# Splitting 682 hidden units into six nearly equal tiles instead of five of 128 and one of 42

### What does this kernel compute?

```python
HID = int(DIM * 4 * 2 / 3)          # 682, with DIM = 256
...
h = shift_token(x)
mu = h.mean(-1, keepdims=True)
var = h.var(-1, keepdims=True)
h = (h - mu) / jnp.sqrt(var + 1e-05) * lg + lb
h = h @ w1 + b1                     # 256 -> 2 * 682
a, g = jnp.split(h, 2, axis=-1)
h = a * jax.nn.gelu(g, approximate=False)
x = x + h @ w2 + b2                 # 682 -> 256
```

### What does the change do?

The tile height is HB = 114, the number of units divided by the number of tiles and rounded up, and the last tile has 682 - 5 * 114 = 112. The number of tiles stays 6. The loads of `w2` and `b1` follow the same split, and a memset of the last tile of `w2` at the start goes away.

```diff
     HT = (HID + P - 1) // P
-    HREST = HID - (HT - 1) * P
+    HB = (HID + HT - 1) // HT
+    HREST = HID - (HT - 1) * HB
...
-                e.dma_start(w2[:, 0:HT - 1, :], w2_in[l, 0:(HT - 1) * P, :].rearrange("(k p) n -> p k n", p=P)).then_inc(s_lw[3], 16)
-                e.dma_start(w2[0:HREST, HT - 1, :], w2_in[l, (HT - 1) * P:HID, :]).then_inc(s_lw[3], 16)
+                e.dma_start(w2[0:HB, 0:HT - 1, :], w2_in[l, 0:(HT - 1) * HB, :].rearrange("(k p) n -> p k n", p=HB)).then_inc(s_lw[3], 16)
+                e.dma_start(w2[0:HREST, HT - 1, :], w2_in[l, (HT - 1) * HB:HID, :]).then_inc(s_lw[3], 16)
...
-            e.memset(w2[:, HT - 1, :], 0.0)
...
                     for m in range(HT):
-                        r = P if m < HT - 1 else HREST
+                        r = HB if m < HT - 1 else HREST
                         for half, done in ((1, s_g), (0, s_a)):
...
                             for k in range(KD):
-                                ins = e.matmul(b[0:r, :], w1[:, k, half * HID + m * P:half * HID + m * P + r], hT[:, k, :],
+                                ins = e.matmul(b[0:r, :], w1[:, k, half * HID + m * HB:half * HID + m * HB + r], hT[:, k, :],
                                                start=(k == 0), stop=(k == KD - 1))
...
                     for t in range(NT):
                         for m in range(HT):
-                            r = P if m < HT - 1 else HREST
+                            r = HB if m < HT - 1 else HREST
```

More of the change, by code:

```diff
@@ L321, in _ @@
                 for half in range(2):
-                    c(b1[:, l, half, 0:HT - 1],
-                      b1_in[l, half * HID:half * HID + (HT - 1) * P].rearrange("(m p) -> p m", p=P), thin=True)
+                    c(b1[0:HB, l, half, 0:HT - 1],
+                      b1_in[l, half * HID:half * HID + (HT - 1) * HB].rearrange("(m p) -> p m", p=HB), thin=True)
                     c(b1[0:HREST, l, half, HT - 1:HT],
-                      b1_in[l, half * HID + (HT - 1) * P:(half + 1) * HID].rearrange("(p m) -> p m", m=1), thin=True)
+                      b1_in[l, half * HID + (HT - 1) * HB:(half + 1) * HID].rearrange("(p m) -> p m", m=1), thin=True)
             for l, w in enumerate((w1, w1_other)):
@@ L694, in _ @@
             e.wait_ge(s_b1p, 1)
-            for rows, ms in ((P, slice(0, HT - 1)), (HREST, slice(HT - 1, HT))):
+            for rows, ms in ((HB, slice(0, HT - 1)), (HREST, slice(HT - 1, HT))):
                 e.tensor_tensor(b1[0:rows, :, :, ms], b1[0:rows, :, :, ms],
@@ L964, in _ @@
                     for m in range(HT):
-                        r = P if m < HT - 1 else HREST
+                        r = HB if m < HT - 1 else HREST
                         c = (l * 2 + half) * HT + m
                         for k in range(KD):
-                            ins = e.matmul(bank[4][0:r, c:c + 1], w[:, k, half * HID + m * P:half * HID + m * P + r],
+                            ins = e.matmul(bank[4][0:r, c:c + 1], w[:, k, half * HID + m * HB:half * HID + m * HB + r],
                                            lnb[:, l, k:k + 1], start=(k == 0), stop=(k == KD - 1))
```

### Where does the old version spend its time?

The page is one execution under the profiler, slowest core; times in us unless marked ns, Lnnn a source line. Parts: engine busy times, 40 slices in busy tenths (PEclk is TensorE's granted clock), DMA queues, the critical chain, the costliest instruction groups (busy, mean ns, idle before and its releaser), DMA issues.

```text
span 2754.1 us, 38437 instructions
## 1 busy us (share of the span) xinstructions
PE 2400.9 (87%) x12654; PEld 1372.6 (50%) x12654; DVE 1543.9 (56%) x4408; ACT 940.2 (34%) x3380; POOL 650.1 (24%) x542
## 2 busy tenths in 40 slices
PE   4888899798997989979898898988989888997988
PEld 3445454455544555445544555545455454543555
DVE  3556555556555565465744656446665565645565
ACT  0442324424244242432334322333323423244231
POOL 1131213213122131231322322213212222123131
PEclk9799898899988999889989898899998999989999
DMA  4100111001100002001020011100101001110011
GB/s 163 57 13 19 54 37 35 24 8 54 47 24 24 29 34 70 1 24 39 24 70 1 24 39 39 55 1 24 60 17 55 1 31 54 35 36 24 8 54 54
DMA packets 54679, 100.64 MB, mean 37 GB/s; under 512 B 11487, under 2 KB 45233, under 8 KB 52153
## 3 DMA queue, kind: packets, MB, share of 16 engines
q1 hardware_dynamic: 54456, 97.84, 10.4%
HBM read 90.79 MB, written 7.04 MB: 36 GB/s over the span
## 4 chain that ended last, share of the span: by engine, by line
PE 38%; issue 34%; DVE 16%; POOL 8%; ACT 3%; SPq 1%; POOLq 0%; DMA 0%; DVEq 0%; ACTq 0%
PE bank L1305 10%; PE bank L1240 4%; DVE scratch L860 4%; PE bank L1322 3%; PE bank L1210 3%; POOL diag L417 3%; PE bank L1144 3%; PE bank L1253 2%; DVE scratch L826 2%; DVE scratch L824 2%; PE bank L1224 2%; PE bank L1198 2%; POOL rnorm L407 2%; ACT scratch L547 2%; DVE scratch L808 1%
## 5 line engine op out<-in xcount | busy, mean ns | idle before, releaser
L1305 PE MATMUL bank<-hT,w 128*128 128x512 f32 (+1 forms) x768 | 341.6, 599 | 0.0
L417 POOL TENSOR_TENSOR diag<-square,neg_max 128x512 bf16<-128x512 f32 x192 | 195.8, 1041 | 610.4 <-DVE neg_max L850 422.5
L743 DVE CUSTOM_DVE_ANT_0 scratch<-bank,near 128x512 f32<-128x512 f32 (+3 forms) x512 | 229.7, 486 | 194.2 <-issue 194.2
L407 POOL TENSOR_TENSOR rnorm<-ssq,half_power 128x8 f32<-128x8 f32 x128 | 236.9, 1863 | 418.8 <-ACT scratch L547 418.4
L523 ACT ACTIVATE scratch<-bank,key_bias 128x256 f32<-128x256 f32 (+3 forms) x512 | 240.8, 524 | 176.7 <-PE bank L1054 170.1
L860 DVE RECIPROCAL scratch<-bank 128x512 f32<-128x512 f32 (+1 forms) x80 | 217.2, 2715 | 134.3 <-PE bank L1240 134.3
L565 ACT ACTIVATE scratch<-bank 128x512 f32<-128x512 f32 (+1 forms) x256 | 125.3, 541 | 481.1 <-PE bank L1210 481.1
L547 ACT ACTIVATE scratch<-bank 128x64 f32<-128x64 f32 x1024 | 211.7, 264 | 135.6 <-PE bank L1144 80.5
L1144 PE MATMUL bank<-wqkv,hT 128*128 128x512 f32 x512 | 240.0, 629 | 14.9 <-ACT hT L533 14.9
L1305 PEld LDWEIGHTS bank<-hT,w 128*128 128x128 f32 (+1 forms) x768 | 135.4, 180 | 189.6 <-issue 187.1
L547 ACT ACTIVATION_READ_ACCUMULATOR scratch<-bank 128x1 f32 x1024 | 209.1, 249 | 0.0
(11 more groups left out here) (175 smaller groups left out, 4026.4 us busy)
## 6 DMA issues: line engine op xcount, KB each, us to landing
wqkv<-in_L_ffn_wqkv_dram SPq DMA_DIRECT2D x17, 1536.0 KB, 6.5
w<-w_scratch SPq DMA_DIRECT2D x16, 1364.0 KB, 5.9
w<-in_L_ffn_w_dram SPq DMA_DIRECT2D x17, 640.0 KB
wo<-in_L_ffn_wo_dram SPq DMA_DIRECT2D x17, 512.0 KB, 3.8
y<-in_L_attn_x_dram SPq DMA_DIRECT2D x9, 512.0 KB, 4.7
mod_row<-mod_scratch SPq DMA_DIRECT2D x8, 512.0 KB, 4.4
x_res<-in_L_attn_x_dram SPq DMA_DIRECT2D x8, 512.0 KB, 3.7
out_dram<-x_res SPq DMA_DIRECT2D x8, 512.0 KB, 3.3
```

Source lines behind the costliest of these rows:

```text
L407: return e.tensor_tensor(dst, src, half_power[:, 0:width], ALU.pow)
L417: return e.tensor_tensor(dst.rearrange("p (t c) -> p t c", t=NT), square[:, 0:1, :].to_broadcast([P, NT, P]), values.rearrange("p (t o) -> ...
L743: e.tensor_tensor_reduce(masked1[:, a, 0:w], bank[a][:, 0:w], near[:, NEAR[it]:NEAR[it + 1]], -1.0, -NEG, ALU.add, ALU.min, neg_max[:, g % ...
L1305: ins = e.matmul(b[0:r, :], w1[:, k, half * HID + m * P:half * HID + m * P + r], hT[:, k, :], start=(k == 0), stop=(k == KD - 1))
```

### What were the times without the change?

| | |
|---|---|
| median of 3 runs | 2768.65 us |
| the profiled execution | 2755.91 us, span 2754.1 us |
| PE busy | 2400.9 us, 87% of the span |
| PE weight loads | 1372.6 us, 50% |
| VectorE, ScalarE, GpSimd busy | 56%, 34%, 24% |
| L1305, first products (PE) | 341.6 us in 768 passes |
| L1322, second products (PE) | 191.1 us in 768 passes |
| mean granted TensorE clock | 0.914 of full |

### What happened to the run time?

Run time went down by 1.6%.

The changed kernel took 2721.6 us (median of 4, 2721.28 to 2727.47), the kernel before 2767.85 us (median of 4): a ratio of 0.9837, 95% interval 0.9815 to 0.9859, or 46.2 us less. The direction was forecast.

A forecast was written before the change was run, and what follows sets the result against it. TensorE was taken to bound the feed-forward part; 0.13 us in L1305, 1.23 us in later token tiles and about 0.25 us in the first gave 1.6 us, 16 times: 26 us less, so 2743 us, range 2734 to 2757.

The forecast's parts named there:

- The direction: Whole kernel: faster by over 0.3%, chance 0.87; within 0.3% 0.09; slower by over 0.3% 0.04.
- the odd tile: Feed-forward products: the tile of 42 costs extra, 0.13 us in L1305, 3 x 0.41 and about 0.25 us in L1322.
- overlap of load and matmul lost when the used size of the array changes: Second products, entering and leaving 42 rows: 0.41 us lost a token tile; 114 and 112 run through like one size.
- The strongest way to the other side: Second products: partial heights are slow, 0.31 us a pass, 47 us more, 2816 us; slower by over 0.3% had chance 0.04.
- any change of size cost: Second products: even 114 to 112 loses time, leaving the kernel near 2768 us; within 0.3% had chance 0.09.
- the base of the sum: Whole kernel: 1.6 us a layer, 16 times, 26 us, all on TensorE's path, taken off the time before.

### Why was the prediction right about the cause and wrong about the time?

The outcome has one cause of its own and one that it set off. **The change's own part, about 26 of 46 us, is the end of the time that TensorE lost at each turn between a tile that needs more than half of the array and one that fits in half.** With five units moved so that the last tile has 62 (beside 124), the kernel took 2783.19 us and the second products were as long as before; with 67 (beside 123) it took 2724.79 us, like the change. The other 20 us, by estimate, are time at TensorE's lower clock level that the shorter batch rows no longer spent.

1. The prediction priced the odd tile at 0.13 us in the first products, 0.41 us in each of three later token tiles and about 0.25 us in the first, 1.6 us a layer, 26 us in all. Right. The last hidden tile went from 3.56 to 3.44 us, the second products of a layer from 11.94 to 10.60 us on the chain of waits, and the two traces divided by stage give 25.7 us over the 16 feed-forward parts.

2. It read this as overlap of load and matmul lost when the used size of the array changes, with 114 and 112 behaving like one size. Right for 114 and 112, and too wide as a rule: with 123 and 67 units there was no gap either (38 weight loads in 8.08 us), with 124 and 62 there were gaps of 0.33 us on either side of the 62 rows. A turn from 123 to 67 costs nothing, one from 124 to 62 does. The Trainium skill, "TensorEngine Tiling (Array Packing)", Tiling Modes, Key Properties, says that a change of the tiling mode, and not just of the tile, drains TensorE. The same page of the Trainium skill, Available Configurations, lists modes of 128, 64 and 32 rows or columns. The traces agree with both in where the time is lost: about 0.2 us for each of the two turns of a token tile (0.41 us together), and the same lengthened passes where this kernel goes to matmuls of 64 columns that run in pairs. That a matmul with 42 or 62 used rows switches the mode is a reading; no record names the mode.

3. The strongest way to the other side was that partial heights themselves are slow, with 2816 us. It did not happen: with 114 and 112 rows 25 loads took 5.27 us, and a token tile took 12 passes of 0.216 us, the pace of 128. Nor does any change of size cost, which would have left the time near 2768 us.

4. The step that failed is the base of the sum. It took 26 us off 2768.65 us and left the granted clock as it was. No term and no rival was about the clock, although the profile showed 0.914 and the profiled execution was 13 us below the timed median, a sign that something else moved the time by that much. Over 35 executions of the kernel before, the span went from 2754.5 us at 0.913 to 2785.7 us at 0.901, at 0.437 us for each us at the lower level (1.2 of 2.4 GHz). The kernel before spent 501 us there on average, the changed one 457: 44 x 0.437 = 19.2 us, and with the 25.7 us that is 44.9 of the 46.2 us measured. The 19.2 us are an estimate, since the slope comes from the spread of the kernel before alone.

5. The clock's gain does not belong to the turns. With the change kept and 1.29 us of matmul passes put back in every layer, without any turn of size, the kernel took 2774.63 us: 53.0 us more, of which 20.6 us are the work and about 31 us, by the same slope, the 71 us more that it spent at the lower level. Nor does the gain simply grow as the kernel gets shorter: with 1.29 us a layer taken away the kernel gained 6.6 instead of 20.6 us, and the clock fell from 0.916 to 0.912 to 0.915. It went with whether the batch rows settle at a length: in four of the changed kernel's seven rows 327.7 to 327.9 us, with the drops of the clock at the same places, where the rows of the kernel before differ from each to the next (328.5 to 337.6 us). With 0.43 us a layer put back, rows of 327.4 us alternated with rows of about 335 us, and the kernel took 2745.69 us.

6. Where the clock falls is seen in the trace. Nearly all of the lower level that differs lies in the attention stages and at the start of the second layer's feed-forward part: the same passes of one local attention, with TensorE busy for 47.4 of 58.8 us or 50.5 of 62.0 us, ran at 0.91 or 0.86, in either kernel. In the first products of the first layer, with 21.52 of 21.52 us busy, the clock is 1.00. The Trainium skill, "TensorE: Matmul & The Clock Gate", Part 1, says that the lower clock is the default state and that activity releases it. The fully busy stretch agrees; why the same attention gets one clock or the other is not decided by it.

What stays open is why the batch rows settle at 327.7 us. The runs show that the clock's share hangs on their length, and not how it is decided.

### What carries over to other kernels?

Look for matmuls whose used rows or columns fit in half of the array between others that do not. The sign is a gap before the weight loads on entering and on leaving, here 0.33 us each time, where 25 loads of tiles above half followed each other in 5.27 us. Splitting the dimension so that every tile is above half takes the gap away at the same number of passes; the split need not be very even, 123 and 67 did as well as 114 and 112. Where the mean granted clock is below 1, a forecast needs a term and a wider range for it, taken from the spread of the executions of the kernel before. Such a gain should be counted apart, since it is easily lost: one product more in one token tile of each layer, 6.9 us of work, made the kernel 24 us longer.

### What did the runs show of the hardware?

- The border lies between 62 and 67 used rows or columns: with 67 rows no gap and with 67 columns the pace of equal tiles (3.44 us), with 62 rows two gaps of 0.33 us and with 62 columns 3.57 us.
- A kernel of one core differs from itself by up to 31 us (2754.5 to 2785.7 us of span), and the difference goes with its time at half the clock (correlation 0.97 over 35 executions). The two kernels in which four of seven batch rows settled stayed within 2721.28 to 2727.47 us.
- Less work can leave a batch row as long as it was: three of seven batch rows took 327.5 to 327.6 us with 2.6 us less to do in each and 3.4 us more at half the clock.
